# The end of the attention in a fused xLSTM attention and FFN kernel: last row by chunks on ACT and DVE, largest x by PE, weight turns in five banks

## The diff under test

- The head norm of the last row leaves POOL. ACT does chunks 0 and 1 (8 activations of 128x64), DVE chunks 2 and 3; the product with the weights, the residual sum and the statistics follow on DVE in two halves.
- The layer norm of the last row tells of each chunk when it is done, and PE's turns and DVE's largest values follow chunk by chunk.
- The largest value over the partitions is found by a transpose on PE, a maximum on DVE and a matmul with a row of ones, in place of POOL's all-reduce.
- The weights are turned in five PSUM banks, one after the other behind the last row's products. Pieces 7 and 8 are copied out after the first integers of x.
- `keep_busy` runs 4 times before the transpose of the largest values and 7 times after the matmul, in place of 14 times at one place.

Lines of the two `step` lists that only took the old calls of `weights_out` and `turn_weights` away are left out of the diff:

```diff
-        psum16 = psum[:, X0:X0 + 2, :].bitcast(F16)
+        turn16 = [psum[:, bank, :].bitcast(F16) for bank in (X0, X1, I0, I1, G)]
...
             def heads(r):
+                if r == B - 1:
+                    return
                 pool.wait_ge(s["norm_rstd"], r + 1)
...
-            reduce_all(1, 0, 1, "xmax_row", "xmax_all")
             reduce_all(12, 10, 2, "gmax_row", "gmax_all")
...
                 act.wait_ge(s["w_tr"], n + 1)
-                nc.scalar.activation(w_parts[n], psum16[:, n % 2, :], ACT.Copy).then_inc(s["w_tr_out"], 1)
+                nc.scalar.activation(w_parts[n], turn16[n % 5], ACT.Copy).then_inc(s["w_tr_out"], 1)
...
                                      ACT.Copy).then_inc(s["first_num"], 1)
+            def last_heads():
+                p = (B - 1) % 2
+                act.wait_ge(s["norm_rstd"], B)
+                act.wait_ge(s["num_ready"], 3 * B)
+                act.wait_ge(s["h_ready"], B - 1)
+                for c in range(2):
+                    for n in range(NH):
+                        first = 1 + n % HP * DH
+                        last = nc.scalar.activation(cen[:, c, n * DH:(n + 1) * DH],
+                                                    num[p][:, c, n // HP, first:first + DH], ACT.Identity,
+                                                    scale=gg[p][:, c, n:n + 1], bias=gm[p][:, c, n:n + 1])
+                last.then_inc(s["last_heads"], 1)
...
                                                 scale=rs2[:, r % 2, c:c + 1], bias=nm2[:, r % 2, c:c + 1])
-                last.then_inc(s["ln2_out"], 1)
+                    if r == B - 1:
+                        last.then_inc(s["ln2_last"], 1)
+                if r < B - 1:
+                    last.then_inc(s["ln2_out"], 1)
...
                 do(first_num, t - 1)
                 do(log_gate, t)
+                if t == 9:
+                    weights_out(0)
+                    weights_out(1)
+                    weights_out(2)
+                    weights_out(3)
+                    weights_out(4)
+                if t == 9:
+                    last_heads()
                 do(ln2, t - 3)
                 if t == 9:
-                    weights_out(3)
+                    weights_out(5)
+                    weights_out(6)
                 do(x2_out, t - 3, 1)
                 do(x2_out, t - 3, 0)
...
-            for t in range(B + 15):
+            for t in range(B + 3):
                 step(t)
...
-            for b in range(1, 5):
+            x_integers(1)
+            for n in range(7, 9):
+                weights_out(n)
+            for b in range(2, 5):
                 x_integers(b)
...
                     pe.wait_ge(s["prob_ready"], 2 * B)
-                wait(pe, "w_tr_out", n - 1)
+                elif n == 2:
+                    pe.wait_ge(s["inter_ready"], B)
+                elif n == 4:
+                    pe.wait_ge(s["args_ready"], B)
+                wait(pe, "w_tr_out", n - 4)
                 for i in range(8):
                     part, at_t = weight_tiles[8 * n + i]
-                    last = nc.tensor.transpose(psum16[:, n % 2, i * P:(i + 1) * P], part[:, at_t:at_t + P], ident16)
+                    last = nc.tensor.transpose(turn16[n % 5][:, i * P:(i + 1) * P], part[:, at_t:at_t + P], ident16)
                 last.then_inc(s["w_tr"], 1)
...
             def x2tr(r, k):
-                pe.wait_ge(s["ln2_out"], r + 1)
+                if r < B - 1:
+                    pe.wait_ge(s["ln2_out"], r + 1)
                 wait(pe, f"turn_out{k}", turn_no("x2", r, k))
                 for c in range(NC):
+                    if r == B - 1:
+                        pe.wait_ge(s["ln2_last"], c + 1)
                     last = nc.tensor.transpose(psum[:, T0 + k, c * P:(c + 1) * P],
...
                 do(intra, t - 3, 3)
+                if t == 10:
+                    turn_weights(0)
+                    turn_weights(1)
+                    turn_weights(2)
+                    turn_weights(3)
+                    turn_weights(4)
+                    turn_weights(5)
+                    turn_weights(6)
+                    turn_weights(7)
+                    turn_weights(8)
                 do(diff, t - 2, 1)
...
-            for t in range(B + 11):
+            for t in range(B + 4):
                 step(t)
...
                 for _ in range(n):
-                    nc.tensor.matmul(psum[:, 6, :], wgT[:, 0, 0, 0:P], wgT[:, 0, 0, 0:S], start=True, stop=True)
+                    nc.tensor.matmul(psum[:, O, :], wgT[:, 0, 0, 0:P], wgT[:, 0, 0, 0:S], start=True, stop=True)
...
                 pe.wait_ge(s[f"turn_out{k}"], 3 * B)
-            pe.wait_ge(s["w_tr_out"], 9)
+            pe.wait_ge(s["w_tr_out"], 7)
+            keep_busy(4)
+            pe.wait_ge(s["xmax_row"], 1)
+            nc.tensor.transpose(psum[0:1, G, 0:P], col(0), ident).then_inc(s["xmax_tr"], 1)
+            pe.wait_ge(s["xmax_one"], 1)
+            nc.tensor.matmul(psum[:, G, P:P + 1], ones[0:1, :], col(4)[0:1, :], start=True, stop=True)\
+                .then_inc(s["xmax_all"], 1)
+            keep_busy(7)
             pe.sem_inc(s["gate_out"], 3)
-            keep_busy(14)
             with pe.Fori(0, B) as tb:
...
             pe.wait_ge(s["gate_out"], 3 * B + 3)
+            pe.wait_ge(s["w_tr_out"], 9)
             pe.sem_inc(s["up_out"], 3)
...
                                 apply_absolute_value=True).then_inc(s["x2_max"], 1)
+            def last_row():
+                r, p = B - 1, (B - 1) % 2
+                dve.wait_ge(s["norm_rstd"], B)
+                dve.wait_ge(s["lnw_ready"], 1)
+                own = cen.rearrange("p c (k j d) -> p (c k) j d", k=KH, j=HP)[:, 2 * KH:NC * KH]
+                g, m = (by_head(t[p].rearrange("p c n -> p (c n)"))[:, 2 * KH:NC * KH].to_broadcast([P, 2 * KH, HP, DH])
+                        for t in (gg, gm))
+                cn.link(V.tensor_tensor(own, values(num[p])[:, 2 * KH:NC * KH], g, ALU.mult))
+                cn.link(V.tensor_tensor(own, own, m, ALU.add))
+                wide = lnw.unsqueeze(1).to_broadcast([P, 2, H])
+                for h in (1, 0):
+                    cs = slice(2 * h, 2 * h + 2)
+                    if h == 0:
+                        dve.wait_ge(s["last_heads"], 1)
+                    V.tensor_tensor(cen[:, cs], cen[:, cs], wide, ALU.mult).then_inc(s["last_norm"], 1)
+                    dve.wait_ge(s["last_norm"], 2 - h)
+                    add = V.tensor_tensor(xh[:, r, cs], cen[:, cs], xh[:, r, cs], ALU.add)
+                    if h == 1:
+                        add.then_inc(s["last_sum"], 1)
+                        dve.wait_ge(s["last_sum"], 1)
+                    else:
+                        add.then_inc(s["h_ready"], 1)
+                        dve.wait_ge(s["h_ready"], B)
+                    for c in range(2 * h, 2 * h + 2):
+                        last = V.bn_stats(st2[:, c, :], xh[:, r, c, :])
+                    last.then_inc(s["last_stats"], 1)
+                dve.wait_ge(s["last_stats"], 2)
+                for c in range(NC):
+                    last = V.bn_aggr(mv2[:, p, c, :], st2[:, c, :])
+                cn.link(last)
+                dve.wait_ge(s["ln2_nm"], r - 1)
+                V.tensor_scalar(mean2[:, p, :], mv2[:, p, :, 0], -1.0, None, ALU.mult)
+                V.tensor_scalar(v2[:, p, :], mv2[:, p, :, 1], LN_EPS, None, ALU.add).then_inc(s["ln2_var"], 1)
+            def last_largest():
+                for c in range(NC):
+                    dve.wait_ge(s["ln2_last"], c + 1)
+                    last = V.tensor_reduce(xmax[:, B - 1 + c:B + c], x2[:, c, :], AX, ALU.max,
+                                           apply_absolute_value=True)
+                last.then_inc(s["x2_max"], 1)
...
-            for t in range(B + 4):
+            for t in range(B + 1):
                 step(t)
+            ln2_stats(B - 2)
+            largest(B - 3)
+            last_row()
+            largest(B - 2)
+            last_largest()
...
             V.tensor_reduce(col(0), xmax, AX, ALU.max).then_inc(s["xmax_row"], 1)
+            dve.wait_ge(s["xmax_tr"], 1)
+            V.tensor_reduce(col(4)[0:1, :], psum[0:1, G, 0:P], AX, ALU.max).then_inc(s["xmax_one"], 1)
             dve.wait_ge(s["xmax_all"], 1)
-            cf.link(V.tensor_scalar(col(2), col(1), 1.0 / QMAX, MIN_SCALE, ALU.mult, ALU.max))
+            cf.link(V.tensor_scalar(col(2), psum[:, G, P:P + 1], 1.0 / QMAX, MIN_SCALE, ALU.mult, ALU.max))
             wait(dve, "h_stored", 16 * B)
```

More of the change, by code:

```diff
@@ L90, in attention_ffn @@
         wdT = keep.take(2, FT, H, dt=F16)
-        xmax = keep.take(B)
+        xmax = keep.take(B - 1 + NC)
         sc = keep.take(64)
@@ L199, in attention_ffn @@
                  "intra first_num num_ready stat_ready norm_var norm_rstd scaled_ready h_ready "
-                 "ln2_stats ln2_var ln2_rstd ln2_nm ln2_out x2_max "
```

(31 more changed lines are left out.)

## The computation

```python
x = x + L0_xattn(layernorm(x), ctx, ctx, ...)   # 4 heads of 64; each head is normalised, times (1 + ln_weight)
x = x + L0_ffn(layernorm(x), w_gate, w_up, w_down)

def L0_ffn(x, ...):
    x = act_qdq(x)                 # scale = max|x| over all rows / 32767, round, times scale
    up = act_qdq(x @ lpbq_dequant(w_up).T)
    gate = act_qdq(x @ lpbq_dequant(w_gate).T)
    sig = fixed_qdq_u16(sigmoid(gate))
    gate = act_qdq(gate * sig)
    o = act_qdq(gate * up)
    return o @ lpbq_dequant(w_down).T
```

## Where the time went without the edit

| what | before |
|---|---|
| median of 3 runs | 527.81 us (527.6 to 528.3) |
| profiled execution: own time, span | 527.65 us, 525.9 us |
| PE, DVE, ACT, POOL busy | 400.9, 408.0, 254.1, 140.7 us |
| last norm factors of a head (POOL) begin | 228.17 us |
| gate projection (L989) begins on the chain of waits | 255.36 us |

### One profiled run, no edit

The page is one execution under the profiler, slowest core; times in us unless marked ns, Lnnn a source line. Parts: engine busy times, 40 slices in busy tenths (PEclk is TensorE's granted clock), DMA queues, the critical chain, the costliest instruction groups (busy, mean ns, idle before and its releaser), DMA issues.

```text
span 525.9 us, 8725 instructions
## 1 busy us (share of the span) xinstructions
PE 400.9 (76%) x3051; PEld 296.3 (56%) x3051; DVE 408.0 (78%) x859; ACT 254.1 (48%) x309; POOL 140.7 (27%) x123
## 2 busy tenths in 40 slices
PE   0798969998989998934999997989860000399997
PEld 0677868887778887933444443434320000188886
DVE  3299676789795886654799998999999999865462
ACT  1351425266372643246643444999995443263400
POOL 2331293769775576662000000000001000000000
PEclk9857586769596887575899999999995555599999
DMA  7910102020202001011000000000000000223452
GB/s 224 348 59 2 41 3 81 0 82 2 80 2 82 22 22 42 0 41 41 0 1 0 0 0 1 1 0 0 0 0 1 0 0 0 80 73 104 144 155 86
DMA packets 27440, 23.90 MB, mean 45 GB/s; under 512 B 904, under 2 KB 27144, under 8 KB 27408
## 3 DMA queue, kind: packets, MB, share of 16 engines
q1 hardware_dynamic: 27408, 23.49, 14.3%
HBM read 15.10 MB, written 8.39 MB: 45 GB/s over the span
## 4 chain that ended last, share of the span: by engine, by line
issue 18%; PE 16%; DVE 12%; ACT 7%; POOL 3%; DVEq 1%; ACTq 0%; POOLq 0%
PE psum L1020 12%; DVE arena L1373 4%; PE psum L989 2%; ACT arena L647 2%; DVE arena L1464 2%; ACT arena L696 2%; ACT arena L686 2%; DVE arena L1452 1%; DVE arena L1372 1%; PE psum L977 1%; DVE arena L1458 1%; POOL arena L430 1%; POOL arena L443 0%; DVE arena L1407 0%; ACT arena L596 0%
## 5 line engine op out<-in xcount | busy, mean ns | idle before, releaser
L989 PE MATMUL psum<-arena 128*128 x576 | 125.9, 379 | 8.7 <-ACT arena L647 7.0
L989 PEld LDWEIGHTS psum<-arena 128*128 128x128 f16 x576 | 56.3, 98 | 78.1 <-issue 12.6
L647 ACT ACTIVATE arena<-psum 128x1024 f32 (+1 forms) x48 | 48.8, 1017 | 34.8 <-PE psum L989 34.8
L1020 PE MATMUL psum<-arena 128*128 128x256 f16 x576 | 63.2, 273 | 0.2 <-DVE arena L1541 0.2
L977 PE MATMUL psum<-arena 128*128 128x512 f16 x26 | 9.3, 532 | 67.5 <-DVE arena L1519 65.7
L1020 PEld LDWEIGHTS psum<-arena 128*128 128x128 f16 x576 | 56.2, 98 | 7.4 <-DVE arena L1541 0.5
L484 POOL PARTITION_ALL_REDUCE arena<-arena x4 | 2.4, 610 | 209.9 <-DVE arena L1488 75.4
L918 PE MATMUL psum<-arena 128*128 128x65 f32 x256 | 47.0, 343 | 0.5 <-DVE arena L1225 0.4
L918 PEld LDWEIGHTS psum<-arena 128*128 128x128 f32 x256 | 43.4, 256 | 2.0 <-issue 1.0
L977 PEld LDWEIGHTS psum<-arena 128*128 128x128 f16 x26 | 3.2, 129 | 73.4 <-DVE arena L1519 66.2
L717 ACT ACTIVATE arena<-arena 128x1536 int16 x16 | 24.1, 1565 | 23.4 <-DVE arena L1511 17.6
(11 more groups left out here) (195 smaller groups left out, 819.3 us busy)
## 6 DMA issues: line engine op xcount, KB each, us to landing
arena<-in_x SPq DMA_DIRECT2D x8, 512.0 KB, 8.1
arena<-in_ctx SPq DMA_DIRECT2D x16, 256.0 KB, 3.9
h_rows<-arena SPq DMA_DIRECT2D x8, 512.0 KB, 2.9
arena<-h_rows SPq DMA_DIRECT2D x8, 512.0 KB, 4.5
out_y<-arena SPq DMA_DIRECT2D x7, 512.0 KB, 3.2
arena<-in_L_ffn_w_gate SPq DMA_DIRECT2D x1, 768.0 KB, 8.8
arena<-in_L_ffn_w_up SPq DMA_DIRECT2D x1, 768.0 KB, 10.3
arena<-in_L_ffn_w_down SPq DMA_DIRECT2D x1, 768.0 KB, 9.0
```

The source lines that it names most:

```text
L647: nc.scalar.activation(gu[:, tb, t * TW:(t + 1) * TW], psum[:, 2 * t:2 * t + 2, :].rearrange("p a b -> p (a b)"), ACT.Copy).then_inc(s[don ...
L989: last = nc.tensor.matmul(psum[:, m, :], wT[:, wp, k, m * P:(m + 1) * P], xs[:, xp, k, ds(tb * S, S)], start=n == 0, stop=n == 3 * KH - 1)
L1020: last = nc.tensor.matmul(ps, os_[:, 2 * p + op, t * S + c * P:t * S + (c + 1) * P], wdT[:, wp, t, :], start=n == 0, stop=n == 3 * FT - 1)
```

## On the chip

Faster: a run takes 1.3% less time than it did.

The changed kernel takes 520.81 us (median; 519.99 to 522.93) against 527.95 us (four executions; 527.6 to 528.3): a ratio of 0.9871, 95% interval 0.9841 to 0.9901. The profiled execution took 520.75 us, its span is 519.0 us. Every ratio leaves out executions that took over 1.5% more than the fastest of the same kernel.

A forecast was written before the change was run, and what follows sets the result against it. PE was taken to bound the gate stage, so the gain is the first projection's 6.7 us shift less about 0.5 us for a colder PE: 527.8 - 6.2 = 521.6 us, 519.9 to 523.8 us in 8 of 10 cases.

The forecast's parts named there:

- PE bounds the gate stage: Gate stage from 255.36 us: PE busy in all of 27.00 us at full clock, so shifting the first projection sets the worth.
- The layer norm was forecast 4.8 us sooner: Last row's layer norm on ACT: begins near 238.9 us instead of 243.67, 4.8 us earlier.
- factors at 231.4 us: Last head norm: its factors are ready at about 231.4 us (228.17 + 2.91 and a short product).
- seven passes of 0.62 on DVE: DVE ahead of the layer norm: seven passes of 128x512, each about 0.62 us by half of L1261's 1.23.
- 2.2 us of statistics: DVE ahead of the layer norm: some 2.2 us of statistics, ready near 237.5 us.
- the 1.3 us on POOL: POOL between DVE's statistics and the layer norm: 1.3 us, so the layer norm starts near 238.9 us.
- The scale was forecast 4.4 us sooner: Scale ahead of the gate projection: ready near 246 us, against 250.4 before.
- transpose, maximum, matmul and scale: Way to the scale, after four idle matmuls of 1.7 us: these four steps take about 1.3 us.
- The first projection was forecast 6.7 us sooner: Start of the gate projection: seven more idle matmuls end near 248.6 us, against 255.36, a shift of 6.7 us.
- a colder PE: First projections on PE: two short runs and a gap may keep the low clock a little longer, costing about 0.5 us.
- the rival that saw a whole row of the gate projection at half clock: Gate projection's first row and beyond at half clock: costs over 7 us, ends about 529 us; chance of slower 0.03.
- The total of 521.6 us: Whole kernel: 527.8 - 6.2 = 521.6 us, with chance 0.94 of being faster by over 0.2%.

## Afterwards

### Why the prediction was right, and where its sum was off

The main cause: the last row's layer norm begins 4.40 us sooner, 11.10 instead of 15.50 us behind the begin of POOL's last power for a head norm. The stretch from that power to the end of the gate stage shrank with it from 93.23 to 87.96 us, by 5.27. Two parts of the change make the 4.40 us, and neither is enough. With the head norm put back on POOL alone, the layer norm began at 15.71 us and the stretch was 91.88. With the weights alone turned and copied as before, it began at 14.45 us and the stretch was 93.97: the norm's factors were ready, but ACT had three weight copies to do first. With the head norm moved and the weights left as they were, it began at 14.43 us.

Behind the layer norm 1.43 us more are gained up to the first projection, which begins 5.83 us sooner. Of these, 0.64 lie between the layer norm and the end of the last copy of x (4.09 us instead of 4.73), where turns on PE now follow chunk by chunk; with the head norm back on POOL and the chunks kept this way took 4.10 us. The other 0.79 lie behind that copy, where the last two weight copies, the idle matmuls and the way of the largest value changed together.

- That PE bounds the gate stage, so that the change is worth what it shifts the first projection, was right. From the first projection to the end of the gate stage 66.2 us went by before and 66.8 after; the rest of the span stayed at 204.5 and 204.9 us.
- The layer norm was forecast 4.8 us sooner and came 4.40 sooner. The chain was right and its sum was not: factors at 231.4 us, seven passes of 0.62 on DVE and 2.2 us of statistics make 237.9, not the 237.5 that stands there, and with the 1.3 us on POOL the layer norm would begin at 239.2, 4.4 us sooner. That these terms then hit is luck, for two of them are wrong and cancel: DVE ran six passes of 128x512, not seven, and a pass took 0.69 us, not 0.62 as half of a pass of 128x1024 (1.23), with 0.73 between begins. The Trainium skill, "VectorE: DVE Perf Modes", section on the TRN2 errata, has (N+151)/0.96 for this kind of pass, 691 ns at N = 512; the trace agrees. Half the elements are not half the time.
- The prediction set the earlier layer norm down to the head norm alone and did not speak of the weight copies. That step was incomplete: the chain of before shows POOL ahead of the layer norm, and hides that ACT, with its copies, would have been the next to hold it. The two runs with the weights turned in two banks and the head norm moved show it, with the layer norm 3.3 us later than in the changed kernel.
- The scale was forecast 4.4 us sooner. Measured behind the power, 22.24 became 18.69: 3.55 us. Besides the 0.40 us of the layer norm, the way from the last copy of x to the scale took 3.5 us and not 3.0: transpose, maximum, matmul and scale took about 1.75 us (243.05 to 244.81 us) where 1.3 was estimated. With the all-reduce put back on POOL, one trace has the scale 1.03 us sooner still.
- The first projection was forecast 6.7 us sooner, less 0.5 for a colder PE. It was 5.83, less 0.56. All 11 idle matmuls ran at the low clock, 1.2 GHz (granted clock 0.50), and so did the first projections, from 247.3 to 248.4 us. That is the price that the prediction named; the rival that saw a whole row of the gate projection at half clock did not come.
- Idle matmuls: 7 in place of 14 in the kernel before gained 1.39 us of the stretch (ratio 0.9967, 0.9934 to 1.0000). They are a side cause.
- The total of 521.6 us came out near the measured 520.81 although the sum was 0.9 us too large (6.2 forecast, 5.27 in the stretch); that closeness is in part luck. By the stretch alone the time would be about 522.5 us, which is in the stated range too. The trace of the changed kernel began the last power 2.05 us sooner than that of before; in a second trace of the changed kernel it began 0.67 us later, with the stretch 88.27 us. In the first of the two traces 16.40 us went by from the last power but one to the last, in the second 19.57, and in the six traces of other kernels 19.12 to 19.59. So a part of the 7.1 us between the medians is the spread of the attention, and 5.0 to 5.3 us is what the two traces of the changed kernel show for the change. What the change does to the attention ahead of the last power, if anything, the runs don't settle: the two ratios of the changed kernel to the kernel before, 0.9871 at first and 0.9881 on another chip, are uncertain by about half a per cent or less, and 5.3 us alone would give 0.990.

### What to carry to other kernels

Before an engine is relieved on a chain, look at what the next engine has queued in program order ahead of its link: here ACT's weight copies took 3.3 of the 4.4 us back as long as they stood there. Where an unchanged part ahead of the change spreads by several us between executions, measure the change from an event that it cannot touch to the end of its stage, in each trace, and read the total only as a check. Before a short serial chain is put through another engine, look at what is queued on that engine in front of it: PE's transpose here stood behind two copies of x and four idle matmuls, and the one trace with POOL's all-reduce in its place has the scale 1.03 us sooner.

### What the runs showed of the hardware

Where its data came early, the first partition all-reduce on POOL began 5.84, 5.97 and 6.01 us behind the end of POOL's last other operation (all-reduce put back on POOL, 7 idle matmuls, kernel before). Where POOL had been idle for 7.0 us, it began 0.14 us behind its data (head norm moved alone: row maximum done at 246.34 + 0.16 = 246.50, all-reduce at 246.64 us). In that trace POOL's record MODIFY_POOL_CONFIG of the all-reduce stands at 239.8 us, right behind the last product, which ended at 239.62. So the pause runs from the end of POOL's earlier work and not from the data, and a chain that ends POOL's work sooner hides it. The Trainium skill, "GPSIMD Engine Reference", section 2.1 on instruction dispatch, gives approximately 6 us for the first call of a freshly loaded kernel; the traces agree.

Executions of one kernel differ with TensorE's granted clock. Around 218 us eight matmuls of 128x65 in f32 took 1.11 us in the first trace of the changed kernel and 1.97 us in the second; the clock from 217.8 to 219.5 us was 1.00 in the one and 0.50 in the other. Fourteen idle matmuls in a row took 4.87 us in the kernel before (clock 0.50 until 253.85 us, then 0.96) and 3.18 us with the head norm moved alone (clock 1.00).
